# Query and key loads cut into sixteen-row terms, and a reordered routing of the last two units, in a two-layer transformer

### Which function is being tuned?

```python
x = _layernorm(x + _L0_attn_ref(x, WQ, WK, WV, WO))      # x (4, 1024, 256), 16 heads of 16, causal softmax
x = _layernorm(x + _L0_ffn_ref(x, ...))                  # 64 experts, 3 per token, 128 slots each
x = _layernorm(x + _L1_attn_ref(x, ...))                 # linear attention
x = _layernorm(x + _L1_ffn_ref(x, ...))                  # 8 experts, 2 per token, 640 slots each
# _L0_attn_ref
scores = jnp.einsum('bhqk,bhsk->bhqs', Q, K) / jnp.sqrt(dk)
attn = jax.nn.softmax(jnp.where(mask, scores, -inf), axis=-1)
out = jnp.einsum('bhqs,bhsk->bhqk', attn, V)
# _L0_ffn_ref
top_l, top_i = jax.lax.top_k(xf @ gate_w + gate_b, 3)
buf = zeros((E, C, D)).at[fe, pos].set(xf[tok], mode='drop')   # pos: place of the token within its expert
```

### What does the change do?

A step's loads are issued term by term: six transfers of 16 rows of `qop` and six of 16 rows of `kop`, where three transfers of each covered 48, 32 and 16 rows, with the query parts repeated by a broadcast and the key parts taken as a range. The bytes are the same. For units 6 and 7 VectorE instead of ScalarE scales the normalized rows; unit 6 is turned (`yt`) inside the sixteenth step, and its logits come before unit 7's output projection.

```diff
-    NLOAD = 2 * len(KEYS) + 1
+    NLOAD = 2 * len(TERMS) + 1
...
         if not ahead:
-            return plan + tail + side[N2]
+            return plan + tail[:-1] + [("yt", UNITS - 2, 0), ("yt", UNITS - 2, 1)] + tail[-1:]
...
     def last_atoms():
 
         u, v = UNITS - 2, UNITS - 1
-        plan = [("at", v, 0), ("at", v, 1), ("yt", u, 0), ("yt", u, 1), ("wo", v, 0), ("wo", v, 1), ("scale", v)]
-        plan += [("lg", u, 0), ("yt", v, 0), ("yt", v, 1), ("exp", u), ("pos", u, 0), ("scatter", u)]
-        return plan + [("lg", v, 0), ("exp", v), ("pos", v, 0), ("scatter", v)]
+        plan = [("lg", u, 0), ("at", v, 0), ("at", v, 1), ("exp", u), ("wo", v, 0), ("wo", v, 1), ("scale", v)]
+        plan += [("pos", u, 0), ("scatter", u), ("yt", v, 0), ("yt", v, 1), ("lg", v, 0)]
+        return plan + [("exp", v), ("pos", v, 0), ("scatter", v)]
...
-                t = 0
-                for qpart in KEYS:
-                    n = len(KEYS) - qpart
-                    rows = slice(t * DK, (t + n) * DK)
+                for t, (qpart, kpart) in enumerate(TERMS):
+                    rows = slice(t * DK, (t + 1) * DK)
                     src = dram["qparts0"].rearrange("k b (g e) x h t -> k (b g) e (x h t)", g=G)[qpart, s]
-                    sp.dma_start(qop[p][rows].rearrange("r x h t -> r (x h t)"),
-                                 src.unsqueeze(0).to_broadcast([n, DK, HG * S])).then_inc(loaded[p], 16)
-                    src = dram["kparts0"].rearrange("k b (g e h) t -> (b g) k e (h t)", g=G, h=HG)[s, 0:n]
+                    sp.dma_start(qop[p][rows].rearrange("r x h t -> r (x h t)"), src).then_inc(loaded[p], 16)
+                    src = dram["kparts0"].rearrange("k b (g e h) t -> k (b g) e (h t)", g=G, h=HG)[kpart, s]
                     sp.dma_start(kop[p][rows].rearrange("r h t -> r (h t)"), src).then_inc(loaded[p], 16)
-                    t += n
...
-                elif kind == "scale":
+                elif kind == "scale" and at[0] < UNITS - 2:
                     scale(*at)
...
+            def scale(u):
+                dve.wait_ge(norm.ready, u + 1)
+                dve.nop(nofuse=True)
+                for i in range(NT):
+                    last = dve.tensor_scalar(y[u % NR][:, i, :], y[u % NR][:, i, :], norm.rs[u % 2][:, i:i + 1],
+                                             norm.shift[u % 2][:, i:i + 1], ALU.mult, ALU.add)
+                last.then_inc(y_ready, 1)
...
                 elif kind in ("scale", "exp", "scatter"):
                     finish()
+                    if kind == "scale" and at[0] >= UNITS - 2:
+                        scale(*at)
```

More of the change, by code:

```diff
@@ L295, in layer_zero @@
     LAG = 2
-    KEYS = [k for q, k in TERMS if q == 0]
-    assert list(TERMS) == [(q, k) for q in KEYS for k in KEYS[:len(KEYS) - q]]
-    NLOAD = 2 * len(KEYS) + 1
+    NLOAD = 2 * len(TERMS) + 1
     NSTORE = 3 * (DT + 1) + G
```

### What does the profiler show before the change?

One profiled execution on the slowest core, in us unless ns is written; L12 is line 12 of the kernel. 1 busy time (PEld: TensorE's weight loads), 2 busy tenths in 40 slices (PEclk: granted clock), 3 DMA queues, 4 the chain that ended last, 5 costly groups with the idle time before them and its releaser, 6 DMA issues. The chain is left out here.

```text
span 2164.3 us, 36527 instructions
## 1 busy us (share of the span) xinstructions
PE 1778.5 (82%) x13152; PEld 1287.0 (59%) x13152; DVE 919.9 (43%) x2650; ACT 828.4 (38%) x1765; POOL 510.9 (24%) x581
## 2 busy tenths in 40 slices
PE   7479899898889882899999998278888773999991
PEld 4124444344434432799999997156666653999991
DVE  2355568766886854010101011356766442111114
ACT  4135555455545550233333322234444421232323
POOL 5002110341241244000000000634654322221210
PEclk9789999999999995899999999689998985999996
DMA  5444643433332220899999995453442303443115
GB/s 159 125 145 126 178 137 93 145 95 99 89 96 55 66 85 30 316 351 337 349 343 342 344 346 207 150 85 77 103 86 46 64 15 125 135 125 75 21 18 163
DMA packets 246634, 321.90 MB, mean 149 GB/s; under 512 B 19486, under 2 KB 214228, under 8 KB 242784
## 3 DMA queue, kind: packets, MB, share of 16 engines
q1 hardware_dynamic: 228448, 291.63, 43.3%
q0 software_dynamic: 18048, 28.45, 6.0%
HBM read 239.78 MB, written 82.21 MB: 149 GB/s over the span
## 5 line engine op out<-in xcount | busy, mean ns | idle before, releaser
L814 ACT ACTIVATE a_prob<-a_ps 128x1024 f32<-128x1024 f32 (+3 forms) x384 | 297.6, 811 | 265.8 <-PE a_ps L676 253.8
L952 DVE TENSOR_REDUCE a_mpart<-a_aux 128x1 f32<-128x512 f32 (+3 forms) x432 | 270.7, 662 | 37.3 <-PE a_aux L654 19.6
L651 PE MATMUL a_aux<-a_kop,a_qop 96*128 96x512 bf16 (+3 forms) x768 | 230.0, 336 | 66.0 <-DMA a_val<-s_values 35.7
L1238 ACT ACTIVATE e_hT<-e_ps_h,ew_b 128x128 f32<-128x128 f32 x512 | 146.5, 369 | 310.4 <-PE e_ps_h L1214 310.3
L676 PE MATMUL a_ps<-a_qop,a_kop 98*128 98x512 bf16 (+3 forms) x768 | 190.4, 338 | 41.0 <-issue 27.9
L651 PEld LDWEIGHTS a_aux<-a_kop,a_qop 96*128 96x128 bf16 x768 | 75.2, 98 | 239.0 <-issue 105.3
L1747 POOL DMA_INDIRECT m_ans<-s_answers,k_gidx x96 | 92.6, 965 | 519.4 <-POOLq L2274 485.2
L882 POOL TENSOR_SCALAR_AFFINE_SELECT a_prob<-a_prob 128x512 f32<-128x512 f32 x128 | 82.2, 642 | 461.8 <-ACT a_prob L814 461.5
L1214 PE MATMUL e_ps_h<-e_xT,e_w 128*128 128x128 f32 x1536 | 179.4, 275 | 0.0
L1214 PEld LDWEIGHTS e_ps_h<-e_xT,e_w 128*128 128x128 f32 x1536 | 175.4, 192 | 0.1
L1190 PE MATMUL e_ps_y<-e_w,e_hT 128*128 128x256 f32 x768 | 173.5, 379 | 0.0
(11 more groups left out here) (257 smaller groups left out, 2772.8 us busy)
## 6 DMA issues: line engine op xcount, KB each, us to landing
e_w<-w SPq DMA_DIRECT2D x96, 1024.0 KB, 8.4
ew_w<-w SPq DMA_DIRECT2D x36, 1024.0 KB, 8.2
f_w<-w SPq DMA_DIRECT2D x12, 1024.0 KB, 7.4
a_val<-s_values SPq DMA_DIRECT2D x16, 512.0 KB
s_slots<-a_empty SPq DMA_DIRECT2D x8, 1024.0 KB, 10.5
e_xs<-s_slots SPq DMA_DIRECT2D x64, 128.0 KB, 7.2
s_answers<-e_ys SPq DMA_DIRECT2D x64, 128.0 KB, 7.6
m_strips<-m_phi SPq DMA_DIRECT2D x64, 128.0 KB, 6.3
```

Of the source, the lines that this page charges most:

```text
L651: mm = pe.matmul(dst, qop[p][0:KR, q // QT, h0 + h, (q % QT) * P:(q % QT + 1) * P], kop[p][0:KR, h0 + h, k0:k0 + kn], start=True, stop=not ...
L814: act.activation(prob[:, n % 4, 2 * u:2 * u + 2, 0:wd], ps_2[u][:, :, 0:wd], ACT.Exp, scale=DK ** -0.5).then_inc(exped, 1)
L952: aux.empty(dve.tensor_reduce(dst, ps[:, 0:nh * kn].rearrange("p (h k) -> p h k", h=nh), AX.X, ALU.max), ("p1", s, i))
L1238: act.activation(hT[t][:, f, :], ps_h[t][f // 4][:, f % 4, :], ACT.Gelu, bias=b1[:, e, f:f + 1]).then_inc(gelu_done, 1)
```

### What were the times without the change?

| what | value |
|---|---|
| time, median of 3 | 2166.95 us (2163.94 to 2172.98) |
| profiled execution | 2166.03 us, span 2164.3 us |
| PE (TensorE) busy | 1778.5 us, 82% |
| DVE (VectorE) busy | 919.9 us, 43% |
| ACT (ScalarE) busy | 828.4 us, 38% |
| POOL (GpSimd) busy | 510.9 us, 24% |
| q1, the DMA queue of SyncE | 291.63 MB, 43.3% of 16 engines |

### Did it help?

Run time went down by 2.5%.

The kernel takes 2113.82 us after the change (median of 4 runs, 2109.91 to 2118.16), against 2169.8 us before in the same comparison; the ratio is 0.9753, 95% interval 0.9732 to 0.9774. The profiled execution spans 2111.5 us, 52.8 us less than before.

A forecast was written before the change was run, and what follows sets the result against it. The prediction took transfers, not arithmetic, to set the time, with loads running on two or three DMA engines. Gains of 22 + 2.7 + 22 + 2 = 48.7 us gave 2118 us, range 2098 to 2146.

The forecast's parts named there:

- The loads' outermost size: In each step's loads, outermost size three, two or one was read as one engine per index; sixteen-row transfers should use all sixteen.
- The rival that the forecast named as the strongest: Sixteen-row transfers all land on one engine: 67 us a step, some 2500 us; slower by over 0.5% given 0.04.
- How much engine 0 carried: In the first step's load, engine 0 was said to carry 768 KB of queries and keys in 33 us, 23 GB/s.
- The first load: Before the first step's scores: balanced load in 5 to 6 us, scores near 59 us instead of 81.29, 22 us gained.
- The waits inside the steps: TensorE before the second scores in later steps: 22 of 27.9 us in five waits gained, other queued work keeps the rest.
- the second load wait: TensorE's second wait for a step's loads, 2.7 us, was to go entirely.
- The row with 11.27 us: In later steps, storing the row maxima was said to block the issuing queue for 11.27 us at 157.47.
- The tail: Unit 6's routing moves ahead of unit 7's moments; GpSimd's 24 scatters stay back to back but start an estimated 2 us earlier.

### Why was the prediction right, and what it mis-sized?

**The loads' outermost size was what held the kernel: right, and shown.** The forecast read the low DMA share as two or three engines at work, because the transfers of queries and keys had three, two or one as their outermost size. Turning only the order of dimensions of the old six transfers, so that the sixteen rows come first, took the kernel from 2167.88 to 2113.72 us (ratio 0.9745, 0.9728 to 0.9761), with no smaller transfer and no new tail. The opposite change, each source of the new twelve transfers viewed as its eight even rows and then its eight odd rows, took 2195.19 us against 2168.66 (ratio 1.012, 1.0084 to 1.0157), at 50 GB/s and a DMA share of one tenth. So the main cause of the gain from 2169.8 to 2113.82 us is the number of DMA engines that a load runs on. The cutting into sixteen-row pieces is one way to get there, and by itself worth nothing: with the old tail the twelve pieces took 2114.35 us, the six turned transfers 2113.72.

The Trainium skill, page "DMA: Bandwidth & Descriptors", section "Why a DMA increments its semaphore by 16 and not by 1", states that a transfer uses the largest number of engines up to 16 that divides the slowest dimension of size above one on both sides. These two runs agree: all engines busy with sixteen rows outermost, one tenth with two.

The rival that the forecast named as the strongest, each sixteen-row transfer landing on one engine and a kernel of some 2500 us, did not come: the DMA share was mostly nine tenths in the first load after the change.

**How much engine 0 carried: counted too high.** The forecast put 768 KB on engine 0, the transfers of a single term (sixteen rows of 8 KB) among them, and got 23 GB/s for an engine from it. In the trace of the kernel before, six rows of 8 KB began in the us from 51 to 52, and 26 in the next, just after the two single-term transfers were issued (51.12 and 51.68 us): these ran on many more engines than three. By the same section of the Trainium skill's page "DMA: Bandwidth & Descriptors", on why a DMA increments its semaphore by 16, a size of one is passed over, so that the single-term transfers already used sixteen engines. The 26 rows agree with that. The rate came out near the measured ones by luck: from 57 to 69 us before the change three engines' worth of DMA time (19.5% of sixteen) moved 60 GB/s, 20 for each, and in the run of even and odd rows two (12.7%, 62 to 75 us) moved 53, 26 for each. The gain did not hang on it.

**The first load: the term that was mis-sized.** The forecast gave 5 to 6 us to a balanced load, first scores near 59 us and a gain of 22 us. Its own terms, the first issue at 48.07 us, 6 us and 2.5 us for six more issues, add up to about 56 us; the rest of the 59 it didn't name. The first step's scores started at 63.98 us, a gain of 17.3, of which 1.2 us is an earlier first issue (46.83 us; it lay between 46.60 and 47.96 in other runs that issue twelve loads). From the first issue it took 17.2 us to move 2 MB of queries, keys and values, about 122 GB/s. The forecast divided the bytes by sixteen engines at the 23 GB/s that it had read for one. A busy engine isn't always an equally fast one: after the change all sixteen were busy and moved 120 GB/s together (48 to 60 us), 7.5 for each, a third of the 380 GB/s that the values' and tokens' transfers reached just after. With transfers of 48, 32 and 16 rows the same bytes came at about 150 to 180 GB/s and the load took 13.9 us; with all query loads ahead of the key loads it took 14.9 us, in one run. What sets this rate stays open.

The Trainium skill, page "SBUF — State Buffer", section "Door 1: The DMA port swizzle", ties the rate to how many of 16 ports the partitions reach, and gives about 109 GB/s for the first sixteen partitions. The 120 GB/s here, with several transfers in flight, lie somewhat above that, and the 150 to 180 of up to 48 rows well above; no run here isolates the ports.

**The waits inside the steps: nearly right in their sum, with one row misread and the clock left out.** Between the first scores and the last half step of the attention the kernel gained 31.3 us, where 24.7 had been forecast: 22 of the 27.9 us that TensorE stood before the second scores (those with the maxima subtracted), and the second load wait of 2.7 us. All 27.9 and the 2.7 went, but waits for the maxima rows' transfers grew by 3.1 us (6.7 to 9.8) and waits for VectorE's maxima by 2.9 (6.3 to 9.2), and TensorE's idle time in this stretch fell by 24.5 us. The forecast had kept 5.9 us of the 27.9 for other queued work; these two waits took back 6.0. The remaining 6.8 us are a term that the forecast put at nothing: the same 4222 matmuls took 610.5 us instead of 617.4, at a mean granted clock of 0.98 instead of 0.95 (1.0 is 2.4 GHz; 0.96 instead of 0.84 in the stretch of 84 to 130 us), TensorE having stood idle less. With the new loads alone they took 608.9 us at 0.98, with the new tail alone 619.4 at 0.95, so this too came with the loads.

The row with 11.27 us that the forecast named as the block of the issuing queue was not one: it groups four issues, two for each half of the maxima, and spans the time between the halves. The block was just ahead of it, two weight loads that took 9.16 and 12.04 us to issue behind the jammed loads, and 0.58 and 0.46 us after the change.

**The tail: there in the trace, not in the time, and larger than forecast.** The forecast gave 2 us, for an earlier start of the scatters; 5.5 us were measured in the trace. With the new tail alone, the first expert started 4.6 us earlier than before, 4.0 us of it in the last half step, where ScalarE had stopped its exponentials for 2.61 us to wait for the normalization of unit 6 and for 2.07 us to scale it, and no longer does. With the new loads alone the first expert started 50.0 us earlier, with both 54.1: the two nearly add up. But the kernel with the tail alone took 2167.66 us, ratio 0.9986 (0.9969 to 1.0004), and the one with the loads alone 2114.35 us, against 2113.82 us with both: the times don't resolve it.

**The sum.** 22 + 24.7 + 2 was forecast, 17.3 + 31.3 + 5.5 measured in the trace, and 1.3 us were given back after the first expert's start, so 52.8 us of span in the two profiled executions; the medians differ by 56.0. That the total, 2118 us forecast and 2113.82 measured, is nearer than its parts is luck: the first load brought 4.7 us less, the stretch inside the steps 6.6 and the tail 3.5 us more, and the forecast subtracted from a median of 2166.95 us where the one in the comparison is 2169.8.

### What carries over to other kernels?

When the DMA share stays at one or two tenths while a transfer is being waited for, look at the outermost dimension of its source: a broadcast of three or a range of two put there leaves most engines without work, and turning the order of the dimensions keeps the transfers large; here it gave 2113.72 us, as good as cutting them. A jammed load shows its full price elsewhere, in the small transfers queued behind it on the same issuing queue. A timeline row that groups several issues spans the time between them, so look at single issues before calling it a block. And waits that go can be worth more than their sum: here the same matmuls also ran 6.8 us shorter, at a higher granted clock.

### What was not expected of the hardware?

All sixteen engines can be at nine tenths and move 131 GB/s in rows of 8 KB to sixteen partitions, and 380 GB/s a few microseconds later: the busy share isn't a measure of bandwidth. With rows of 8 KB two engines moved 26 GB/s each, three 20 and sixteen 7.5, so eight times the engines gave a little over twice the rate (53 and 120 GB/s). Viewing neighbouring rows as 2 by 8 changed nothing (first scores at 64.58 us), while viewing them as even and odd rows took the same load from sixteen engines to two, and the first scores to 83.06 us.
